# Sums and products of a 12,500-row stream on one core: TensorE's unrolled body as two loops over fewer buffers, and another split of the sums

**Profile.** How to read it: one execution, slowest core, us unless ns; L and a number is a source line. 1 busy time by engine, 2 the same in 40 slices (tenths; PEclk the granted TensorE clock), 3 DMA queues, 4 the chain that set the end, 5 groups by cost and what they waited for, 6 DMA issues and landing times.

```text
span 137.8 us, 1161 instructions
## 1 busy us (share of the span) xinstructions
PE 96.0 (70%) x408; PEld 27.8 (20%) x408; DVE 87.3 (63%) x104; ACT 1.9 (1%) x3; POOL 88.9 (64%) x106
## 2 busy tenths in 40 slices
PE   0529988758738978578577577587587586598880
PEld 0002322212202313113112112122122122131230
DVE  0027757758638577577577577577577586599863
ACT  3000000000000000000000000000000000000010
POOL 2029758658637577577577577586586586589850
PEclk9999999999996899999999999999999999999999
DMA  5999999999999999999999999999999999999702
GB/s 152 394 439 414 419 465 409 419 455 419 404 444 439 404 434 455 404 414 472 404 414 452 424 404 434 450 404 434 445 414 414 460 419 409 414 427 405 309 10 76
DMA packets 4567, 54.73 MB, mean 397 GB/s; under 512 B 510, under 2 KB 766, under 8 KB 1362
## 3 DMA queue, kind: packets, MB, share of 16 engines
q1 hardware_dynamic: 4418, 54.53, 93.8%
q10 hardware_dynamic: 144, 0.13, 0.3%
HBM read 54.40 MB, written 0.26 MB: 397 GB/s over the span
## 4 chain that ended last, share of the span: by engine, by line
DMA 79%; POOL 13%; issue 2%; SPq 1%; DVE 1%; PE 0%; POOLq 0%; DVEq 0%
DMA ring<-in_packed_dram 79%; POOL total L273 13%; SPq L135 1%; PE sum_ps L183 0%; POOLq L57 0%; POOL total L298 0%; DVE turned L234 0%; SPq L129 0%; DVE result L245 0%; DVEq L57 0%; DVE inverse L237 0%; DVE factor L241 0%; POOLq L272 0%; SPq L134 0%; DVE positive L238 0%
## 5 line engine op out<-in xcount | busy, mean ns | idle before, releaser
L151 PE MATMUL acc<-ring 128*64 128x512 f32 x352 | 84.5, 626 | 32.8 <-DMA ring<-in_packed_dram 32.8
L273 POOL TENSOR_TENSOR total<-total,ring 128x336 f32<-128x336 f32 x86 | 77.4, 900 | 34.3 <-DMA ring<-in_packed_dram 29.2
L204 DVE TENSOR_TENSOR run_sum<-run_sum,ring 128x688 f32<-128x688 f32 x86 | 75.9, 882 | 36.3 <-DMA ring<-in_packed_dram 34.1
L151 PEld LDWEIGHTS acc<-ring 128*64 128x64 f32 x352 | 24.4, 142 | 93.7 <-DMA ring<-in_packed_dram 52.0
L151 PE MATMUL acc<-tail_x 128*64 128x512 f32 x32 | 7.5, 602 | 0.8 <-DMA tail_x<-in_packed_dram 0.8
L273 POOL TENSOR_TENSOR total<-total,tail_x 128x336 f32<-128x336 f32 x8 | 7.2, 899 | 1.0
L204 DVE TENSOR_TENSOR run_sum<-run_sum,tail_x 128x688 f32<-128x688 f32 x8 | 7.1, 883 | 1.1 <-DMA tail_x<-in_packed_dram 0.5
L209 DVE TENSOR_TENSOR run_sum<-ring 128x688 f32<-128x688 f32 x1 | 0.9, 883 | 9.5 <-DMA ring<-in_packed_dram 9.5
L278 POOL TENSOR_TENSOR total<-ring 128x336 f32<-128x336 f32 x1 | 1.6, 1579 | 8.0 <-DMA ring<-in_packed_dram 8.0
L151 PE MATMUL acc<-head_x 84*64 84x512 f32 x4 | 2.0, 1086 | 4.3 <-DMA head_x<-in_packed_dram 4.3
L151 PEld LDWEIGHTS acc<-tail_x 128*64 128x64 f32 x32 | 2.0, 136 | 6.1 <-DMA tail_x<-in_packed_dram 3.5
(11 more groups left out here) (19 smaller groups left out, 4.8 us busy)
## 6 DMA issues: line engine op xcount, KB each, us to landing
ring<-in_packed_dram SPq DMA_DIRECT2D x22, 2176.0 KB, 42.8
tail_x<-in_packed_dram SPq DMA_DIRECT2D x3, 1088.0 KB, 46.8
tail_x<-in_packed_dram SPq DMA_DIRECT2D x2, 544.0 KB, 40.4
head_x<-in_packed_dram SPq DMA_DIRECT2D x1, 357.0 KB
near_x<-in_packed_dram SPq DMA_DIRECT2D x1, 288.0 KB, 31.3
far_x<-in_packed_dram SPq DMA_DIRECT2D x1, 256.0 KB, 27.4
out_dram<-result SPq DMA_DIRECT2D x1, 128.0 KB, 1.8
out_dram<-result ACTq DMA_DIRECT2D x1, 128.0 KB, 1.8
```

Of the source, the lines that this page charges most:

```text
L151: mm = nc.tensor.matmul(acc[DIM * h:DIM * (h + 1), :], tile[0:k, c, BATCH:WIDTH], tile[0:k, c, HALF * h:HALF * (h + 1)], start=first, stop ...
L204: nc.vector.tensor_tensor(sums[0:k], sums[0:k], quarters(x)[:, :, 0:SHARE], ALU.add).then_inc(dve_added, 1)
L273: nc.gpsimd.tensor_tensor(sums[0:k], sums[0:k], quarters(x)[:, :, SHARE:QUARTER], ALU.add).then_inc(pool_added, 1)
```

**Old kernel.**

| what | value |
|---|---|
| time, median of 3 runs | 139.74 us |
| profiled execution: its own time, its span | 139.63 us, 137.8 us |
| TensorE busy, instructions | 96.0 us (70%), 408 matmul and 408 weight load records |
| VectorE busy | 87.3 us (63%) |
| GpSimd busy | 88.9 us (64%) |
| input read from HBM | 54.40 MB |
| share of the chain that ended last | DMA 79%, GpSimd 13% |

**Reference program.**

```python
# inputs: 1024 x 12500 fp32, embeddings: 12500 x 64 fp32
out = jnp.matmul(inputs, embeddings)
s = jnp.sum(inputs, axis=-1, keepdims=True)
out = jnp.where(s > 0, out / s, jnp.zeros_like(out))
```

**Patch.** Slots of the body go from 22 over nine buffers to 21 over three buffers, and the tail from five pieces with buffers of their own to eight pieces (2, 2, 1, 1, 2, 2, 1, 1) over four buffers, which are filled twice. TensorE's instructions for the body become a loop of 7 turns over three slots, and those for the tail a loop of 2 turns over four pieces, with waits against a value computed from the turn. The other engines stay unrolled. VectorE takes 180 instead of 172 columns of each 256, GpSimd 76 instead of 84.

```diff
-SLOTS = 9
-BODY_SIZE = 4
-BODY = 22
-TAIL = [2, 2, 2, 1, 1]
+RING = [4, 4, 4]
+SLOTS = len(RING)
+TURNS = 7
+SMALL = [2, 2, 1, 1]
+SMALL_SLOTS = len(SMALL)
+SMALL_TURNS = 2
+BODY = TURNS * SLOTS
+TAIL = SMALL * SMALL_TURNS
...
-    SHARE = 172
+    SHARE = 180
...
-        ring = [sb(f"ring{j}", [P, BODY_SIZE, WIDTH]) for j in range(SLOTS)]
+        ring = [sb(f"ring{j}", [P, c, WIDTH]) for j, c in enumerate(RING)]
         head_x = sb("head_x", [P, 1, WIDTH])
-        tail_x = [sb(f"tail_x{i}", [P, c, WIDTH]) for i, c in enumerate(TAIL)]
+        small = [sb(f"small{j}", [P, c, WIDTH]) for j, c in enumerate(SMALL)]
...
             for i in range(len(TAIL)):
-                sp.dma_start(tail_x[i][:].rearrange("p c w -> p (c w)"), source(tail[i])
-                             ).then_inc(tail_landed[i], 16)
+                if i >= SMALL_SLOTS:
+                    sp.wait_ge(multiplied, BODY + i - SMALL_SLOTS + 1)
+                    sp.wait_ge(dve_added, small_count(i - SMALL_SLOTS))
+                    sp.wait_ge(pool_added, small_count(i - SMALL_SLOTS))
+                sp.dma_start(small[i % SMALL_SLOTS][:].rearrange("p c w -> p (c w)"), source(tail[i])
+                             ).then_inc(small_landed[i % SMALL_SLOTS], 16)
...
-            for n in range(BODY):
-                pe.wait_ge(landed[n % SLOTS], 16 * (n // SLOTS + 1))
-                for c in range(BODY_SIZE):
-                    mm = multiply(ring[n % SLOTS], c)
-                mm.then_inc(multiplied, 1)
-            for i, size in enumerate(TAIL):
-                pe.wait_ge(tail_landed[i], 16)
-                for c in range(size):
-                    multiply(tail_x[i], c)
+            with pe.Fori(0, TURNS, 1) as turn:
+                for j in range(SLOTS):
+                    pe.wait_ge(landed[j], 16 * turn + 16)
+                    for c in range(RING[j]):
+                        mm = multiply(ring[j], c)
+                    mm.then_inc(multiplied, 1)
+            with pe.Fori(0, SMALL_TURNS, 1) as turn:
+                for j in range(SMALL_SLOTS):
+                    pe.wait_ge(small_landed[j], 16 * turn + 16)
+                    for c in range(SMALL[j]):
+                        mm = multiply(small[j], c)
+                    mm.then_inc(multiplied, 1)
```

More of the change, by code:

```diff
@@ L28, in layout @@
     add("head", 1, FIRST_ROWS, WIDTH)
-    for _ in range(BODY):
-        add("body", BODY_SIZE, P, BODY_SIZE * WIDTH)
+    for n in range(BODY):
+        add("body", RING[n % SLOTS], P, RING[n % SLOTS] * WIDTH)
     for c in TAIL:
@@ L88, in rec_kernel @@
         head_landed = sem("head_landed")
-        tail_landed = [sem(f"tail_landed{i}") for i in range(len(TAIL))]
+        small_landed = [sem(f"small_landed{j}") for j in range(SMALL_SLOTS)]
         near_landed = sem("near_landed")
@@ L118, in added_count, with small_count @@
         def added_count(n):
-            return BODY_SIZE * (n + 1)
-        CHUNK_ADDITIONS = added_count(BODY - 1) + sum(TAIL)
+            return sum(RING[m % SLOTS] for m in range(n + 1))
+        def small_count(i):
+            return added_count(BODY - 1) + sum(TAIL[:i + 1])
+        CHUNK_ADDITIONS = small_count(len(TAIL) - 1)
         ADDITIONS = CHUNK_ADDITIONS + 2
@@ L216, in _ @@
                     dve.wait_ge(landed[n % SLOTS], 16 * (n // SLOTS + 1))
-                for c in range(0 if n else 2, BODY_SIZE):
+                for c in range(0 if n else 2, RING[n % SLOTS]):
                     add(ring[n % SLOTS][:, c, 0:BATCH])
             for i, size in enumerate(TAIL):
-                dve.wait_ge(tail_landed[i], 16)
+                dve.wait_ge(small_landed[i % SMALL_SLOTS], 16 * (i // SMALL_SLOTS + 1))
                 for c in range(size):
-                    add(tail_x[i][:, c, 0:BATCH])
+                    add(small[i % SMALL_SLOTS][:, c, 0:BATCH])
             dve.wait_ge(dve_added, CHUNK_ADDITIONS)
@@ L286, in _ @@
                     pool.wait_ge(landed[n % SLOTS], 16 * (n // SLOTS + 1))
-                for c in range(0 if n else 2, BODY_SIZE):
+                for c in range(0 if n else 2, RING[n % SLOTS]):
                     add(ring[n % SLOTS][:, c, 0:BATCH])
             for i, size in enumerate(TAIL):
-                pool.wait_ge(tail_landed[i], 16)
+                pool.wait_ge(small_landed[i % SMALL_SLOTS], 16 * (i // SMALL_SLOTS + 1))
                 for c in range(size):
-                    add(tail_x[i][:, c, 0:BATCH])
+                    add(small[i % SMALL_SLOTS][:, c, 0:BATCH])
             pool.wait_ge(pool_added, CHUNK_ADDITIONS)
```

**Estimate beforehand.** The prediction took the input stream to set the pace, a slot every 5.20 us. It summed 139.74 - 1.26 (loop) - 0.15 (split) + 0.15 (refill) = 138.5 us, range 137.9 to 139.4 us.

**Effect.** The edit hardly moved the run time (+0.43%).

| kernel | median of 20 runs | lowest, highest |
|---|---|---|
| before | 139.7 us | 139.47, 140.14 |
| after | 140.4 us | 139.49, 141.1 |

The ratio is 1.0043 with a 95% interval of 1.0025 to 1.0062, so the change made the kernel 0.4% slower, and its runs spread over 1.6 us where those of before spread over 0.7 us. Medians here are over all runs and ratios over the undisturbed ones alone, so the two can differ a little. The profiled execution of after took 140.05 us, with a span of 138.1 us against 137.8 us.

What follows compares the result with a forecast made beforehand.

Steps and rivals of the forecast that it cites:

- the refill of the small buffers: In the tail, the first refill waits for three engines with only four chunks (5.2 us) queued; estimated cost 0.15 us.
- The gain from the loop on TensorE: Looping TensorE's code removes most instruction packets and so the late landing at 41.92 us; claimed gain 1.26 us.
- The reading of the late landing: At 41.92 us, TensorE's unrolled code moves over one of sixteen DMA engines, which then trails; 1.26 us never made up.
- The split of the sums: At the end, GpSimd's adds of 304 instead of 336 elements shorten by some 0.07 us each; claimed gain 0.15 us.
- three ring buffers suffice: In the body, a slot is used up 3.9 us after it lands, with two more queued; no cost counted.
- The strongest way to a slower kernel: Each backward jump of TensorE's loop fetches code again, about 0.6 us per turn, giving about 142.7 us; chance of slower 0.11.

**Why the prediction was wrong.**

The forecast was 138.5 us, 1.2 us faster; the kernel took 140.4 us, 0.7 us slower. Two terms of the sum were mis-sized. The mechanism behind the gain was right.

**Main cause: the refill of the small buffers, put at 0.15 us, costs 1.3 us.** With eight tail buffers in place of four shared ones, and all else equal (body as a loop, tail unrolled on TensorE), the ratio to the kernel before falls from 1.0033 to 0.9942, which is 1.3 us. The forecast took it that four chunks, 5.2 us of stream, are still queued when the first small buffer comes free. That was the wrong step. The additions go in order: VectorE is busy with the last body slot until 118.0 us (114.21 + 3.77), and only then adds the two chunks of the first small piece, so the buffer is free at 119.95 us. The refill is issued at 120.00 us, and the last of the four small pieces is there at 122.16 us: 2.2 us of landings were left, not 5.2 us. On most of the DMA engines it was less still. Each transfer lands in sixteen parts, whose times the trace has: fourteen parts of that last piece were down by 121.28 us, 1.3 us after the issue, and only the two latest came at 121.69 and 122.11 us. The rate fell to 283 and 148 GB/s and was back at 426 GB/s only 2 us after the issue. The first part of the last half chunk came at 131.55 us, and at 130.29 us with eight tail buffers: 1.26 us later. The Trainium skill, "SBUF — State Buffer", section "The DMA setup-cost knee (why "@ 1 MiB" ≠ asymptote)", fits a transfer as about 2 us plus its bytes at 436 GB/s; by that page, as an estimate, this refill of 1.11 MB takes 4.6 us, and 2 us of it are what the queue must still hold when it is issued. The trace agrees: the parts of the refill landed 4.5 to 5.1 us after the issue, and 1.3 us left on most engines were too little. The second refill came late too: 128.39 - 125.13 = 3.26 us after the first, where two chunks take 2.6 us, and 4.14 us with the buffers still shared and only TensorE's tail code unrolled. The runs of the changed kernel also vary more, 1.6 us in 20 runs against 0.6 us in ten without the wait; that this comes from the timing of the refill is likely, not shown.

**The gain from the loop on TensorE, put at 1.26 us, is 0.6 us.** The reading of the late landing was right: code that moves over one DMA engine makes that engine trail the others. In the kernel before, a packet of 16,384 bytes begins on the instruction queue at 39.25 us and takes 1.11 us; 15 data packets run beside it, where 16 ran just before, and the data packet after it takes 1.12 us instead of 0.65 us. In the next slot 15 of the 16 parts land within 0.28 us and the last comes 1.53 us after the first; in the slot before, all 16 came within 0.29 us. With eight tail buffers, the body unrolled takes 139.72 us and looped 139.1 us (by the ratios 1.0 us apart, 1.0017 with an interval of 0.9985 to 1.0049 against 0.9942); unrolled, one slot lands 1.06 us late at 41.86 us, looped it lands on time.

The wrong step was to count the whole delay as gain. A slot can be used only when its latest part is there (in the kernel before the 21st slot's came at 114.72 us, and VectorE began at 114.74 us), so a delay counts only by its distance to the next latest engine. Two smaller packets of 8,192 bytes, code of VectorE and GpSimd, move at 64 to 66 us and 74 to 76 us in both cases and make two other engines late. Behind the large delay they cost nothing; with it gone, landings are late at 67 us, and in the changed kernel at 78 us too. When VectorE's and GpSimd's bodies were loops as well, these packets moved at 125.7 and 130.2 us and both landings were on time. The parts of the 21st slot, the last half chunk and the time of the same execution show it in a row:

| kernel | first part of slot 21, us | latest part behind it, us | last half chunk landed, us | time, us |
|---|---|---|---|---|
| before | 113.14 | 1.58 | 131.95 | 139.63 |
| new split alone | 112.89 | 1.89 | 131.94 | 139.46 |
| eight tail buffers, body unrolled | 112.91 | 1.67 | 131.85 | 139.40 |
| ring of seven, loop | 112.83 | 1.71 | 131.82 | 139.37 |
| ring of three, loop | 112.91 | 1.07 | 131.31 | 138.81 |
| the same, loops on VectorE and GpSimd | 112.95 | 0.36 | 131.23 | 138.72 |
| changed kernel | 112.98 | 1.20 | 132.42 | 140.05 |

The first parts come within 0.31 us of each other; what the code packets change is the latest one. 1.67 - 1.07 = 0.60 us is what the loop on TensorE gains. The Trainium skill, "Runtime: NRT & Kernel Launch", section "Instruction fetch mechanics", calls the cost of crossing a 16 KiB boundary of the code "mostly hidden". The three packets of 16,384 bytes agree with its block size; the cost does not, since in a kernel bound by its stream it shows as 1.06 to 1.26 us.

**The split of the sums, put at 0.15 us, is right.** Alone on the kernel before it gives a ratio of 0.9976 (0.9958 to 0.9995), some 0.2 to 0.3 us.

**That three ring buffers suffice is right, as far as the noise lets one see.** Three ring buffers and the smaller tail pieces, with no loop and no wait in the tail, give 139.72 us (ratio 1.0017, 0.9985 to 1.0049) against 139.47 us (0.9976, 0.9958 to 0.9995) for the kernel before with the new split. That is 0.25 us by the medians and 0.6 us by the ratios, whose intervals overlap; the last half chunk landed at 131.85 and 131.94 us in the executions profiled, so the stream lost nothing. Seven buffers instead of three were 0.4 us slower, for the longer code.

**The strongest way to a slower kernel, a fetch at each backward jump, did not happen.** The instruction queue with TensorE's packets (q8, three before) is absent from the changed kernel's page, and no landing is late once a turn. This agrees with the rule of the same page and section of the Trainium skill that a jump costs a fetch only where its target is outside the pages held. That way had put one packet at half of the 1.26 us; the first alone makes the whole delay.

Summed by the medians: 139.71 - 0.24 (split) + 0.25 (shallow ring and smaller pieces) - 0.62 (loop) + 1.3 (refill) = 140.4 us, the measured time. The terms are steps from one kernel to the next, so that they add up is no proof by itself.

**What to carry to other kernels.**

Where a stream sets the time, size a reused buffer by the moment when its last reader lets go of it, with that reader's backlog from the buffers before, and compare it with what is still queued at that moment; a small buffer behind a large one inherits the large one's backlog. And where a delay is to be removed, ask for the second-latest: only the distance to it is won. Shorter code on the engine with the most instructions was worth 0.6 us here, but only while all of its code stayed short: the loop over seven slots lost most of it again. A count of packets over the whole run does not say whether they hurt; look at when they move. The count for the loops on VectorE and GpSimd stayed at two while both packets went from the body to the tail.

**What the runs showed of the hardware.**

- The same slot, landing at 41.8 to 41.9 us, was late by 1.06 to 1.26 us in all four kernels whose TensorE code in front of that point was straight (before, new split alone, body unrolled, loop over seven slots), whether the instruction queue moved one packet or three in all. In the four kernels with a loop over three slots it was on time, though three of them moved one packet too, at 129.8 to 131.3 us.
- Further packets cost little beside the first (0.07 us in the kernel before, 0.23 us with the new split alone, both on the slot at 88.8 us), because each made another engine late: in the kernel before, one part of a slot came 1.53 us behind the first part after the packet at 39.25 us, and two parts, by 1.50 and 1.57 us, after the one at 82.21 us. Had both fallen on one engine, its lag would have grown to about 3 us, an estimate from these two.
- An engine that fell behind did not catch up while the queue was full: in the kernel before, the latest part of each slot stayed 1.49 to 1.53 us behind the first from 41.9 us until the next packet at 82.21 us.
- In straight code TensorE's packets began at 39.25, 82.21 and 123.59 us, some 32 to 33 chunks of work apart at 1.3 us a chunk.
- A break of the stream shows in GB/s before it shows in the DMA share: 283 GB/s at a share of 1.00 in the first microsecond, 148 GB/s at 0.59 in the second.
- A few register operations for each addition did not slow VectorE: four additions took 3.77 us in the loop as in straight code.
